# A redrawn step order for a graph layer, with diagonal matrices on GpSimd and source rows spread by TensorE

## The chip, the cores and the metric

The kernel runs on one core of one Trainium2 chip. The metric is the device time of one execution in microseconds (us), and the number for a kernel is the median of its runs. The core has TensorE (PE, matrix products into the accumulation memory PSUM), VectorE (DVE), ScalarE (ACT), GpSimd (POOL), SyncE (SP), which here only issues DMA transfers, and 16 DMA engines.

## The reference

Four layers work on x (2048 x 512, float32) and adj (2048 x 2048, nonnegative weights). Each adds its output to x and takes the normalized x, with negative entries cut, as its input. The change touches the first layer, the second one's end and the start of the fourth.

```python
# layer 0: two steps; A is a top-p softmax, R a normalized adjacency
S = S + eye(n);  R = S / clip(S.sum(axis=1, keepdims=True), 1e-12)
Xf, Xa = X, X
for s in range(2):
    A = adj_from_feats(Xa, W1, W2, W3)     # below
    Xf = R @ Xf
    Xa = A @ Xa
    Z = Z + (Xf @ U1s[s] + Xa @ U2s[s])
# adj_from_feats: logits = Xa W1 W2 (Xa W3)^T; of each row keep the largest
# entries whose softmax sums to 0.9, and take the softmax of these again
...
# layer 3: graph attention with 8 heads of 64, then an MLP
e = leaky_relu(e_src[:, :, None] + e_dst[:, None, :], 0.2)
att = softmax(where(adj > 0, e, NEG));  h = elu(att @ Wh)
```

Layer 1 is masked softmax attention over all 2048 rows. Layer 2 is attention over listed pairs.

## The kernel before, in words

One program runs phase after phase on one core: graph_phase (layer 0, from 0 to about 1584 us), project_phase (queries and keys of layer 1, to 1709 us), attention_phase (layer 1, to about 2273 us), a block for layer 2 that is not entered with these inputs beyond a branch, and gat_mlp_phase (layer 3, to the end). Rows are worked on in 16 tiles of 128 rows.

**graph_phase.** For each step s and tile i (written `what:s.i`):
- `scores` (PE, L911) makes the 128x2048 logits from a query tile and the keys KK; a query tile comes by DMA from q_dram into q_tile, which holds two of them.
- `max` (DVE, L614) takes the row's largest entry, and `exp` (ACT, L757) makes the softmax numerators into one of ten slots of g_prob.
- The top-p threshold is found by 21 rounds of bisection in each tile. DVE searches the tiles 1-4, 6-9, 11-13 and 15 in batches of up to four: a round (`rnd`) is one 128x2048 pass for each tile (L643) and a few ops on 128x4. ACT searches tiles 0, 5, 10, 14 alone, and part of tile 15's rounds, by passes `S` (L768) and `R` (L772) with five ops on 128x1 behind them. While DVE passes, GpSimd makes the two possible next trial values of the batch (`hl`, L584 and L585), so that DVE picks one of them.
- `mask` (DVE, L666) drops what lies under the threshold.
- Then PE turns the masked row (`tr`, L866) and multiplies it with the features (`mm`, L987); the result is turned (`turn`, L866), and multiplied with the weights: `kq` (L997) gives keys and queries of step 1, `uy` and `ue` (L1005, L1007) terms of the output. `kqe`, `uye` and `uee` are ACT's copies out of PSUM for them (L693).
- `rel` is the product of R with the features, one tile of 15.6 us on PE. It uses the transposed adjacency, and a diagonal matrix diag = identity x degree (`dg`, made by ACT at L833 before). There is one diag buffer, so `dg` waits for the `rel` before it (diag_used), and `rel` waits for diag_made.
- `addo` (GpSimd, L592) adds two 128x512 rows in step 1. `deg` (ACT, L718) sums adjacency rows.

Nothing is scheduled by a planner: the order of each engine's items is a table of strings, ORDER, one for PE, ACT, DVE, POOL and SP each, in the program itself, and each engine walks its own in order and waits on semaphores. SP's table orders the DMA issues. The seam between steps 0 and 1 is where step 1's keys depend on all of step 0's tiles: `kq` results go to DRAM (`kqout`) and come back (`kkin`, `q`) before the first `scores:1.0`; the first six tiles of scores of a step are computed in a row, the ramp.

**attention_phase** (L1150). Turns i = 0 to 19. At turn i PE makes the logits of tile i, transposes and applies the weights of tile i-1 (16 blocks, psO), and later turns transpose the rows of tile i-3 and multiply with the GAT weights (psM). ACT copies each of these out of PSUM in its own fixed order; `layer_norm_sqrt` (L72) are two tiny square roots per tile that DVE asks for between. Row groups of 512 give the GAT's source terms (src_T, 8x512, L1313), which go to src_dram.

**gat_mlp_phase** (L1796). For pair p of heads it needs for each head the source terms spread over 128 partitions: `load_source(p)` brings them from src_dram by a broadcasting DMA into e_source, and `raise_source(p)` (ACT, L1931) takes their exponential with src_bias. DVE then makes probabilities (L2017) from source, reach and edge, and PE multiplies them (L2048).

## Time and profile before

| | |
|---|---|
| median of 3 runs | 2709.21 us (2708.86 to 2711.81) |
| profiled execution | 2711.97 us |
| its span | 2710.2 us (1.8 us lie around it) |
| mean granted TensorE clock | 0.971 |

The profile is of one execution. Its span is cut below into stretches, with the busy time of each engine in each: "41.53 (x152)" is 41.53 us of work in 152 instructions. A row of the timeline gives the start, the length, the engine, the line, output and inputs, and in brackets the idle time of the engine before it and what ended that. Busy time alone does not name the bound: a stretch's bound is the engine that hardly idles, or the chain whose links wait on each other.

### The profile page before, as it was taken

The page shows a single profiled execution, that of the slowest core. Times are in us where ns is not written, and L with a number is a line of the kernel's source. Part 1 is how long each engine was busy: PE and PEld are TensorE (multiplying, and loading weights), DVE is VectorE, ACT ScalarE, POOL GpSimd, SP SyncE. Part 2 cuts the span into 40 slices and gives each one's busy share as a digit, 9 for nine tenths or more (in the row PEclk, how much of TensorE's full clock was granted, in tenths as well). Part 3 has the DMA queues.
Part 4 walks back from the last instruction along what each step waited for, and adds up shares of the span by engine and source line. Part 5 has one row for each costly group of instructions (what it writes and reads, how often), then busy time and mean ns, then how long its engine had stood idle before and what let it go on. Part 6 is the DMA issues. An engine that isn't in the chain of part 4 may idle for free. (4 is left out here: it accounts for less than half of the span.)

```text
span 2710.2 us, 23118 instructions
## 1 busy us (share of the span) xinstructions
PE 2489.5 (92%) x7880; PEld 1094.1 (40%) x7880; DVE 2148.1 (79%) x2437; ACT 1554.1 (57%) x2497; POOL 451.6 (17%) x276
## 2 busy tenths in 40 slices
PE   5899899888997999999989889999999995999999
PEld 3344344344453433444434444444444442222224
DVE  5899999999965999999999976355555554899883
ACT  6899999999417999998699411122222224021202
POOL 0332122245301321223346100000000000000000
PEclk9899899999998999999999999999999997999999
DMA  7323111110001342223220030332222222001202
GB/s 245 126 86 107 53 38 34 38 40 28 29 18 54 105 136 75 72 72 99 78 87 24 24 132 31 105 102 96 94 93 94 93 78 79 30 19 48 87 9 86
DMA packets 142156, 199.54 MB, mean 74 GB/s; under 512 B 14672, under 2 KB 89296, under 8 KB 136528
## 3 DMA queue, kind: packets, MB, share of 16 engines
q1 hardware_dynamic: 142032, 197.99, 22.5%
q8 instruction: 65, 1.06, 0.2%
q14 instruction: 59, 0.48, 0.1%
HBM read 151.61 MB, written 46.33 MB: 73 GB/s over the span
## 5 line engine op out<-in xcount | busy, mean ns | idle before, releaser
L643 DVE SCALAR_TENSOR_TENSOR g_junk<-g_prob,g_next_trial 128x2048 uint8<-128x2048 f32 x462 | 1096.4, 2373 | 15.5
L772 ACT ACTIVATE g_junk_act<-g_prob,g_neg_trial 128x2048 uint8<-128x2048 f32 x175 | 350.2, 2001 | 3.2
L768 ACT ACTIVATE g_junk_act<-g_prob,g_neg_trial 128x2048 uint8<-128x2048 f32 x175 | 350.0, 2000 | 2.3
L584 POOL TENSOR_SCALAR g_met_trial<-g_next_trial 128x4 f32<-128x4 f32 (+1 forms) x126 | 183.3, 1455 | 1005.2 <-DVE g_next_trial L649 696.0
L2017 DVE SCALAR_TENSOR_TENSOR e_prob<-e_source,reach,edge 128x2048 f32<-128x2048 f32 (+1 forms) x160 | 298.5, 1919 | 40.7 <-PE e_acc L2048 14.4
L987 PE MATMUL g_psum<-g_B,g_late_room 128*128 128x512 f32 x512 | 241.2, 619 | 32.4 <-ACT g_late_room L698 23.0
L2048 PE MATMUL e_acc<-e_prob,Wh 128*64 128x512 f32 x1024 | 231.0, 601 | 21.3 <-ACT Wh L1937 20.2
L987 PE MATMUL g_psum<-room,g_late_room 128*128 128x512 f32 x512 | 235.5, 607 | 9.7 <-ACT g_late_room L698 7.4
L585 POOL TENSOR_SCALAR g_next_trial<-g_next_trial 128x4 f32<-128x4 f32 (+1 forms) x126 | 235.0, 1865 | 9.0
L1404 PE MATMUL t_psO<-V,t_PT 128*128 128x512 f32 x512 | 230.0, 597 | 0.5 <-ACT t_PT L1313 0.5
L1385 PE MATMUL t_psL<-hT,Wh 128*128 128x512 f32 x512 | 222.5, 592 | 3.9 <-DVE room L1267 2.4
L942 PE MATMUL g_psum<-g_B,g_adj_T 128*128 128x512 f32 x512 | 222.7, 592 | 2.2 <-DMA g_adj_T<-in_adj_t_dram 2.2
L942 PE MATMUL g_psum<-room,g_adj_T 128*128 128x512 f32 x512 | 223.6, 595 | 0.0
L987 PEld LDWEIGHTS g_psum<-g_B,g_late_room 128*128 128x128 f32 x512 | 97.9, 198 | 149.2 <-issue 108.6
L942 PEld LDWEIGHTS g_psum<-room,g_adj_T 128*128 128x128 f32 x512 | 97.9, 191 | 123.8 <-issue 123.8
L1385 PEld LDWEIGHTS t_psL<-hT,Wh 128*128 128x128 f32 x512 | 97.0, 190 | 126.1 <-issue 122.8
L942 PEld LDWEIGHTS g_psum<-g_B,g_adj_T 128*128 128x128 f32 x512 | 97.1, 190 | 125.2 <-issue 121.3
L1246 DVE TENSOR_TENSOR t_x_rows<-t_x_rows,t_o_row 128x512 f32<-128x512 f32 x16 | 11.1, 692 | 170.4 <-ACT t_o_row L1343 170.4
L614 DVE TENSOR_REDUCE g_neg_max<-g_psum 128x1 f32<-128x2048 f32 x32 | 73.0, 2290 | 92.1 <-PE g_psum L911 91.6
L987 PEld LDWEIGHTS g_psum<-room,g_late_room 128*128 128x128 f32 x512 | 96.2, 195 | 121.9 <-issue 110.4
L2048 PEld LDWEIGHTS e_acc<-e_prob,Wh 128*64 128x64 f32 x1024 | 70.5, 138 | 179.4 <-issue 158.1
L1404 PEld LDWEIGHTS t_psO<-V,t_PT 128*128 128x128 f32 x512 | 94.4, 192 | 101.9 <-issue 100.9
(215 smaller groups left out, 3102.5 us busy)
## 6 DMA issues: line engine op xcount, KB each, us to landing
g_adj_T<-in_adj_t_dram SPq DMA_DIRECT2D x256, 128.0 KB, 2.4
room<-in_adj_dram SPq DMA_DIRECT2D x16, 1024.0 KB, 8.1
room<-in_adj_t_dram SPq DMA_DIRECT2D x16, 1024.0 KB, 6.0
g_late_room<-in_adj_dram SPq DMA_DIRECT2D x12, 1024.0 KB, 5.2
y<-g_late_room SPq DMA_DIRECT2D x32, 256.0 KB, 3.2
g_row_in<-y SPq DMA_DIRECT2D x32, 256.0 KB, 2.9
x<-t_x_rows SPq DMA_DIRECT2D x32, 256.0 KB, 2.6
e_source<-src SPq DMA_DIRECT2D x8, 1024.0 KB, 6.6
```

What stands on the lines that cost most here:

```text
L584: nc.gpsimd.tensor_scalar(met_trial[:, k % 2, 0:w], next_trial[:, k % 2, 0:w], hi, None, ALU.mult).then_inc(choices_set, 1)
L585: nc.gpsimd.tensor_scalar(next_trial[:, (k + 1) % 2, 0:w], next_trial[:, k % 2, 0:w], lo, None, ALU.mult)\
L614: nc.vector.tensor_reduce(neg_max[:, n:n + 1], L(i), AX.X, ALU.max, negate=True).then_inc(max_done, 1)
L643: chain(nc.vector.scalar_tensor_tensor(out=junk[:, :], in0=row, scalar=at[:, m:m + 1], in1=row, op0=ALU.is_ge, op1=ALU.mult, accum_out=mas ...
L768: chain(nc.scalar.activation(junk_act[:, :], row, ACT.Sign, bias=neg_trial[:, :], accum_out=balance[:, :]))
L772: chain(nc.scalar.activation(junk_act[:, :], row, ACT.Relu, bias=neg_trial[:, :], accum_out=excess[:, :]))
L942: mm = nc.tensor.matmul(bank, adj_T[:, m % RING, jj, :], rows[:, j, :], start=False, stop=(j == NT - 1))
L987: mm = nc.tensor.matmul(bank, PT[:, m % 2, jj * P:(jj + 1) * P], rows[:, j, :], start=(j == 0), stop=(j == NT - 1))
L1385: mm = nc.tensor.matmul(psL[:, c * 512:(c + 1) * 512], qT[:, k, i * P:(i + 1) * P], hT[:, k, c * 512:(c + 1) * 512], start=(k == 0), stop= ...
L1404: mm = nc.tensor.matmul(psO[:, :], PT[:, (j * CH + c) % 4, n * P:(n + 1) * P], V[:, m, :], start=(m == 0), stop=(m == NT - 1))
L2017: nc.vector.scalar_tensor_tensor(out=tile_of(q, j, e), in0=source[:, p % 2, e, lo:hi], scalar=reach[:, j, h:h + 1], in1=edge[:, j, lo:hi], ...
L2048: mm = nc.tensor.matmul(acc[use % RING][e * HID:(e + 1) * HID, :], head_rows(2 * p + e, j), tile_of(q, j, e)[:, c * C:(c + 1) * C], start= ...
```

## The change

Five things are changed.

1. The tables of all five engines are new. The kinds and numbers of items stay, except that DVE's batch of tile 15 in step 1 has 13 rounds where it had 14, and ACT's part of it 8 where it had 7. The first graph step's `inv:0.0` comes after 6 rounds (9 before).
2. All 32 `dg` items move from ACT's table to POOL's, between two `hl`. The order of waits (inverse_done, diag_used) stays.
3. "Direct keys": the last five tiles whose keys are computed (FETCHED = 11) have them copied by ACT from PSUM into both halves of KK; they used to go to DRAM and back. Their `kkin` items are gone.
4. Query tiles 2 and 3 of step 0 are loaded into kq_row, which is idle then; they used to wait until q_tile was free.
5. "Early sources": at turn NT (16) of attention_phase SP reads src_dram's first 1536 columns back into a row buffer; PE spreads the source rows of heads 0 and 1 by products of the rows with a column of ones-in-one-row (8 products of 512 columns) into PSUM banks that are then free; ACT takes the exponentials from PSUM. The broadcasting load and the exponential of the first pair leave gat_mlp_phase. ACT's square roots of the last rows stand at other places among its copies.

Lines of the code that moved, and what is new:

```diff
-    AHEAD, SLOTS, RAMP, STRAIGHT, EARLY = 4, 10, 6, 10, 8
+    AHEAD, SLOTS, RAMP, STRAIGHT, EARLY, FETCHED = 4, 10, 6, 10, 8, 11
...
+hl:0.0 hl:0.0 hl:0.0 hl:0.0 hl:0.0 hl:0.0 hl:0.0 dg:0.0 hl:0.0 hl:0.0 hl:0.0 hl:0.0 hl:0.0 dg:0.1 hl:0.0 hl:0.0 dg:0.2 hl:0.0
...
+                elif what == "dg":
+                    pool.wait_ge(inverse_done, 1)
+                    if related[s, i]:
+                        pool.wait_ge(diag_used, related[s, i])
+                    nc.gpsimd.tensor_scalar(diag[:, :], ident[:, :], degree[:, i:i + 1], None, ALU.mult).then_inc(diag_made, 1)
...
                 elif what == "kqe":
                     m = place[s, i]
...
+                    bank = psS[s_turn["kq", s, i] % 2]
+                    act.wait_ge(s_filled, f_turn["kq", s, i] + 1)
+                    act.wait_ge(scores_done, 2 * NT)
+                    for half in range(2):
+                        nc.scalar.copy(KK[half * A:(half + 1) * A, i * P:(i + 1) * P], bank[0:A, 0:P]).then_inc(kk_copied, 1)
+                    nc.scalar.copy(kq_row[A:2 * A, m % 2, :], bank[A:2 * A, 0:P]).then_inc(q_staged, 1)
...
-                    nc.scalar.activation(diag[:, :], ident[:, :], ACT.Copy, scale=degree[:, i:i + 1]).then_inc(diag_made, 1)
...
-                            pe.wait_ge(kk_in, 32 * NT)
+                            pe.wait_ge(kk_in, 32 * FETCHED)
+                            pe.wait_ge(kk_copied, 2 * (G + NT - FETCHED))
...
+                if i == NT:
+                    sp.wait_ge(ones_counted, NT)
+                    sp.wait_ge(src_out, 16 * (NT // T - 1))
+                    sp.dma_start(early_src, src_dram[:, 0:(NT - T) * P]).then_inc(src_back, 16)
...
+            act.wait_ge(pair_filled, 1)
+            nc.scalar.activation(first_pair[:, 0, :], psL[:, :], ACT.Exp, scale=1 - SLOPE, bias=src_bias[:, 0:1])
+            act.wait_ge(pair_filled, 2)
+            for c in range(CH):
+                nc.scalar.activation(first_pair[:, 1, c * 512:(c + 1) * 512], odd_banks[c][:, :], ACT.Exp, scale=1 - SLOPE,
+                                     bias=src_bias[:, 1:2])
...
+            def spread_source(h, c):
+                row = src_T[:, :] if c == CH - 1 else early_src[:, c * 512:(c + 1) * 512]
+                there = odd_banks[c][:, :] if h else psL[:, c * 512:(c + 1) * 512]
+                return nc.tensor.matmul(there, ident[0:HEADS, h:h + 1].broadcast_to([HEADS, P]), row, start=True, stop=True)
...
-            load_source(0)
...
-            raise_source(0)
```

Three places show how instructions are moved. **ACT in the opening of step 0**, before: exp:0.1 to exp:0.5 (L757) and the row sums `deg` (L718) between them, then the first search round of tile 0 (L766 to L774).

```order
L757 ACT_TABLE_LOAD
L757 ACTIVATE g_prob,g_total<-g_psum,g_neg_max 128x2048 x2
L718 ACTIVATE g_late_room,g_degree<-g_late_room 128x2048
L757 ACTIVATE g_prob,g_total<-g_psum,g_neg_max 128x2048 x2
L718 ACTIVATE g_late_room,g_degree<-g_late_room 128x2048
L757 ACTIVATE g_prob,g_total<-g_psum,g_neg_max 128x2048 x2
L766 ACTIVATE g_neg_trial<-g_total 128x1
```

After, the same place. L767 is exp, L728 the row sum, L778 and L782 the two passes of a search round:

```order
L767 ACT_TABLE_LOAD
L767 ACTIVATE g_prob,g_total<-g_psum,g_neg_max 128x2048
L728 ACTIVATE g_late_room,g_degree<-g_late_room 128x2048
L767 ACTIVATE g_prob,g_total<-g_psum,g_neg_max 128x2048
L776 ACTIVATE g_neg_trial<-g_total 128x1
L777 ACTIVATE g_goal<-g_total 128x1
L778 ACTIVATE g_junk_act,g_balance<-g_prob,g_neg_trial 128x2048
L782 ACTIVATE g_junk_act,g_excess<-g_prob,g_neg_trial 128x2048
L783 ACTIVATE g_above<-g_balance,g_n_column 128x1
L784 ACTIVATE g_lack<-g_above,g_goal,g_neg_trial 128x1
```

A whole search round of tile 0 now stands behind exp:0.1, and a second one behind exp:0.3; before, all six exps were done ahead of the first.

**PE at the seam**, before: the last mm of step 0 (the x8 row of L987), turn:0.15 (L866, g_late_room), ue:0.11 (L1007), kq:0.15 (L997), uy:0.12 and ue:0.12 (L1005, L1007 x8), then six tiles of step 1's scores (L911).

```order
L987 MATMUL g_psum<-room,g_late_room 128x512 x8
L866 MATMUL g_psum<-ident,g_late_room 128x128 x4
L1007 MATMUL g_psum<-g_U,g_prob 128x512 x4
L997 MATMUL g_psum<-g_prob,g_w 128x128 x4
L1005 MATMUL g_psum<-room,ident 128x512
L1007 MATMUL g_psum<-g_U,g_prob 128x512 x8
L911 MATMUL g_psum<-g_KK,g_q_tile 128x512 x24
L1005 MATMUL g_psum<-room,ident 128x512
```

After, with kq at L1019, scores at L933, uy and ue at L1027 and L1029:

```order
L1009 MATMUL g_psum<-room,g_late_room 128x512 x8
L884 MATMUL g_psum<-ident,g_late_room 128x128 x4
L1019 MATMUL g_psum<-g_prob,g_w 128x128 x4
L1027 MATMUL g_psum<-room,ident 128x512
L1029 MATMUL g_psum<-g_U,g_prob 128x512 x4
L933 MATMUL g_psum<-g_KK,g_q_tile 128x512 x24
L1027 MATMUL g_psum<-room,ident 128x512
L1029 MATMUL g_psum<-g_U,g_prob 128x512 x8
```

Between kq:0.15 and the scores only uy:0.15 is left; the uy and ue of tiles 11 and 12 went behind the scores.

**ACT at the end of attention_phase**, before: the last weights' exponential (L1339), the output of tile 14 (L1343), the sources of the third group (t_src_T), the square roots (L72), then the copies of turned rows and weights (L1313).

```order
L1339 ACTIVATE room,t_total<-room,t_neg_max 128x2048
L1343 ACTIVATE t_o_row<-t_psO,t_inv_total 128x512
L1313 COPY t_src_T<-t_psT 8x512
L72 ACT_TABLE_LOAD
L72 ACTIVATE t_rstd<-t_rstd 128x1 x2
L1313 COPY t_HT<-t_psT 128x512
L1313 COPY t_PT<-t_psT 128x512 x4
L1343 ACTIVATE t_o_row<-t_psO,t_inv_total 128x512
L1317 COPY Wh<-t_psM 128x4x128
L72 ACTIVATE t_rstd<-t_rstd 128x1 x2
L1313 COPY t_HT<-t_psT 128x512
```

After, where L1343 is the copy of turned blocks and L1380 the output:

```order
L1376 ACTIVATE room,t_total<-room,t_neg_max 128x2048
L1380 ACTIVATE t_o_row<-t_psO,t_inv_total 128x512
L1343 COPY t_src_T<-t_psT 8x512
L1343 COPY t_HT<-t_psT 128x512
L1343 COPY t_PT<-t_psT 128x512 x2
L72 ACT_TABLE_LOAD
L72 ACTIVATE t_rstd<-t_rstd 128x1
L1343 COPY t_PT<-t_psT 128x512
L72 ACTIVATE t_rstd<-t_rstd 128x1
L1343 COPY t_PT<-t_psT 128x512
L1380 ACTIVATE t_o_row<-t_psO,t_inv_total 128x512
L72 ACTIVATE t_rstd<-t_rstd 128x1
```

No square root stands ahead of the first copies of turned blocks any more; each is between two copies.

## Rows read from the trace of the kernel before

**Rows 1.** Windows: window, length, busy of PE PEld DVE ACT POOL, clock, DMA, GB/s

```profile
0.00:76.00 76.00, 41.53 (x152) 22.10 (x152) 40.61 (x111) 42.74 (x60) 0.68 (x6) 0.91 0.67 234
76.00:794.00 718.00, 653.21 (x1802) 304.89 (x1803) 688.97 (x760) 615.92 (x983) 207.16 (x126) 0.97 0.17 54
794.00:856.00 62.00, 50.51 (x156) 22.18 (x154) 13.56 (x6) 29.28 (x45) 0.00 (x0) 0.89 0.10 30
856.00:1560.00 704.00, 652.35 (x1705) 296.26 (x1706) 681.34 (x726) 604.80 (x959) 239.60 (x140) 0.97 0.25 77
2224.00:2290.00 66.00, 33.37 (x95) 15.81 (x93) 29.71 (x55) 18.46 (x37) 0.40 (x1) 0.77 0.25 93
```

**Rows 2.** Waits of DVE, 76 to 794 us: total, count, longest

```profile
DVE g_neg_max L614 <- PE g_psum L911: 8.4, 4, 2.5
DVE g_goal L625 <- ACT g_prob L757: 3.9, 1, 3.9
```

**Rows 3.** Waits of DVE, 856 to 1560 us

```profile
DVE g_neg_max L614 <- PE g_psum L911: 10.1, 4, 4.6
```

**Rows 4.** Timeline of the opening

```profile
53.97 5.86 PE L911 MATMUL g_psum<-g_KK,g_q_tile 64*128 64x512 f32 x16 [5.96 <-DMA g_q_tile<-q]
...
66.62 1.97 ACT L757 ACTIVATE g_prob<-g_psum,g_neg_max 128x2048 f32<-128x2048 f32 x1 [0.35 <-DVE g_neg_max L614]
...
73.48 2.29 DVE L614 TENSOR_REDUCE g_neg_max<-g_psum 128x1 f32<-128x2048 f32 x1 [6.89 <-PE g_psum L911]
...
76.09 2.35 DVE L643 SCALAR_TENSOR_TENSOR g_junk<-g_prob,g_next_trial 128x2048 uint8<-128x2048 f32 x1
```

**Rows 5.** ACT's groups by form, 100 to 700 us: busy, mean ns, idle before

```profile
L772 ACT ACTIVATE g_junk_act<-g_prob,g_neg_trial 128x2048 uint8<-128x2048 f32 x82 | 164.0, 2001 | 1.3
...
L774 ACT ACTIVATE g_lack<-g_above,g_goal,g_neg_trial 128x1 f32<-128x1 f32 x82 | 31.7, 387 | 2.7
...
L833 ACT ACTIVATE g_diag<-ident,g_degree 128x128 f32<-128x128 f32 x11 | 4.4, 400 | 0.3
```

**Rows 6.** Timeline of the seam between the two steps

```profile
793.78 1.09 PE L866 MATMUL g_psum<-ident,g_prob 128*128 128x128 f32 x8 [0.61 <-DVE g_prob L666]
...
830.85 4.49 DVE L614 TENSOR_REDUCE g_neg_max<-g_psum 128x1 f32<-128x2048 f32 x2 [36.93 <-PE g_psum L911]
...
853.79 2.29 DVE L614 TENSOR_REDUCE g_neg_max<-g_psum 128x1 f32<-128x2048 f32 x1 [2.69 <-PE g_psum L911]
...
856.40 2.38 DVE L643 SCALAR_TENSOR_TENSOR g_junk<-g_prob,g_next_trial 128x2048 uint8<-128x2048 f32 x1
```

**Rows 7.** Timeline of GpSimd and VectorE in a search round

```profile
86.12 2.39 POOL L584 TENSOR_SCALAR g_met_trial<-g_next_trial 128x4 f32<-128x4 f32 x1 [5.20 <-DVE g_next_trial L649]
...
1141.13 2.35 DVE L643 SCALAR_TENSOR_TENSOR g_junk<-g_prob,g_next_trial 128x2048 uint8<-128x2048 f32 x1
...
1141.43 3.17 POOL L592 TENSOR_TENSOR g_late_room<-g_late_room,g_row_in 128x512 f32<-128x512 f32 x1 [2.53 <-ACT g_late_room L693]
...
1143.53 3.23 DVE L643 SCALAR_TENSOR_TENSOR g_junk<-g_prob,g_next_trial 128x2048 uint8<-128x2048 f32 x1
```

**Rows 8.** Timeline from the end of the attention to the GAT's start

```profile
2230.88 1.12 PE L1362 MATMUL t_psT<-ident,room 128*128 128x128 f32 x4 [4.80 <-ACT t_HT L1313]
...
2231.79 5.72 PE L1404 MATMUL t_psO<-V,t_PT 128*128 128x512 f32 x8
...
2237.78 3.60 PE L1404 MATMUL t_psO<-V,t_PT 128*128 128x512 f32 x8
...
2256.71 5.29 PE L1375 MATMUL t_psM<-t_w,t_HT 128*128 128x512 f32 x8 [4.15 <-ACT t_HT L1313]
...
2269.82 0.57 ACT L1313 COPY t_src_T<-t_psT 8x512 f32<-8x512 f32 x1 [2.33 <-PE t_psT L1362]
...
2283.17 3.90 ACT L1931 ACTIVATE e_source<-e_source,src_bias 128x2048 f32<-128x2048 f32 x2 [10.28 <-DMA e_source<-src]
...
2285.21 6.88 DVE L2017 SCALAR_TENSOR_TENSOR e_prob<-e_source,reach,edge 128x2048 f32<-128x2048 f32 x3 [12.92 <-ACT e_source L1931]
```

342 lines of the change are left out of this document (192 added, 150 removed).

## The prediction, as it was put on record

> **What bounds the kernel now.** I read the views in this order: the windows, DVE's waits, the timelines at the places where DVE or PE stands idle, and last ACT's groups and GpSimd's ops. In the windows the reader is to see which engine has no room left. From 76 to 794 us DVE is busy 689.0 of 718 us, and from 856 to 1560 us 681.3 of 704, while PE has 653.2 and 652.4, ACT 615.9 and 604.8 [rows 1]. So the graph layer is bound by DVE's search, and only two things change its time: DVE's own work and DVE's gaps. Its gaps are few. In step 0 it waits four times for PE's scores, 8.4 us in all, and once 3.9 us for ACT's exp [rows 2]. In step 1 it waits 10.1 us for scores, of which 2.7 end at 853.8 us in the ramp, so 7.4 lie in the search [rows 3, 6]. At the opening its longest idle is 6.9 us, and the seam between the steps costs it 36.9 us in a row [rows 4, 6]. After the graph the bound is PE, apart from the stretch from 2224 to 2290 us, where PE is busy 33.4 of 66 us at a mean clock of 0.77 and no engine is near full [rows 1]: a chain from engine to engine, in which each wait counts in full.
>
> **The change part by part.**
>
> *Diagonals off ACT.* 32 ops of 0.40 us go [rows 5]: 12.8 us of ACT's time. ACT has 102 and 99 us to spare in the two stretches [rows 1], so by itself this is worth nothing; it pays only where DVE waited for ACT, which is counted below.
>
> *Diagonals on GpSimd.* GpSimd has room: its first `hl` op took 2.39 us and it had idled 5.20 us before [rows 7]. A diagonal placed in that idle costs the search nothing in time of the queue, if PE has used the old one. What it may cost is the neighbour. No row shows a 128x128 op of GpSimd beside a DVE pass. The nearest rows are `addo`, 128x512 with two inputs: it ran from 1141.43 to 1144.60, and the DVE pass beside it took 3.23 us where the one before took 2.35 [rows 7], so 0.88 us more. The other end is nothing: beside the `hl` ops passes take 2.35 us all the same. A diagonal reads a quarter of the columns and one of two inputs, an eighth of addo's reading: 0.88 / 8 = 0.11, rounded up to 0.13 for its write. 31 of them lie beside the search: **+4.1 us**, with 0 and 31 x 0.88 = 27 as the ends. I take the small value, as the op is small.
>
> The rows say that GpSimd's op and DVE's pass slow each other. The Trainium skill, GPSIMD Engine Reference, section 8 (Key points), says why this edit could be a bad one: GpSimd shares its SBUF interfaces with VectorE, which conflicts with DVE instructions that have two SBUF inputs, and DVE is about twice as fast at elementwise work. The trace agrees as to the addo pass. By its section 3.1, some 1.03 cycles an element, 128 columns would be held for an estimate of 0.11 us each, 3.4 us in all for 31, against the 4.1 of the sum.
>
> *The opening.* DVE's first search pass stands at 76.09 us, behind its last max at 73.48, which waited 6.89 us for scores that waited 5.43 us for a query tile; the tile before waited 5.96 [rows 4]. The early load of query tiles 2 and 3 takes those waits away. But the pass also needs exp 1 to 4, and ACT's new order puts two search rounds of tile 0 ahead of exp:0.4. A round is two passes of 2.00 us and five small ops of 0.39 [rows 5], 5.95 and with the gaps 6.1 us. Before, exp:0.4 ended at 66.62 + 1.97 = 68.6 [rows 4]. 68.6 + 2 x 6.1 = 80.8, and about a microsecond for a row sum that now stands ahead too, less what was idle: 81.8, first pass at 82.2. **+6.1 us**. The other end is 0, if ACT gets to its rounds earlier since the scores come some 5 us earlier.
>
> *The search of step 0.* exp:0.9 now stands behind fewer of ACT's ops (three diagonals and a copy less), and `rele` of later tiles are later: I take the 3.9 us wait as gone, **-3.9**. Of the 8.4 us of waits for scores I let 3 stay: for tiles 14 and 15 PE has 10.9 and 4.5 us less to do ahead of them in the new table (item costs as in the timeline, rel 15.6, mm 3.6), but DVE also asks three rounds earlier, and for tile 11 PE has more; **-5.4**, with 0 and -8.4 as ends. DVE's own work in step 0 is the same. So the last mask ends at 793.75 + 6.1 - 3.9 - 5.4 = 790.5.
>
> *The seam.* From the last mask to the first max are 37.1 us [rows 6]. PE's part of it is the last tr and mm, turn, and kq:0.15, and then the way of the keys through DRAM, which ran hidden beneath uy:0.12 and ue:0.12, 7.0 us of PE work. With keys copied straight to KK, three copies of about 0.3 us under uy:0.15 (4.5 us) replace that, and ue:0.11 (3.6 us) is behind the scores too. The scores then begin about 27 us after the mask, where they took 35: -8.3. The ramp gives some back: ACT's table has one more round between exp:1.0 and exp:1.4, +6.1. **-2.2**; ends: +6 (PE waits for ACT's copies as long as it did for the DMA) and -8.3 (the round hides). PE falls to a lower clock there either way (0.89 mean [rows 1]).
>
> *Step 1.* DVE has one single-tile round less, 2.35 us and 0.6 of small ops: **-3.0**; ACT has one more, hidden by its 99 us. The 7.4 us of waits for scores: rel:1.0 and others stand behind the scores in the new table; I let 1 stay, **-6.4**, ends 0 and -7.4.
>
> Graph layer: 6.1 - 3.9 - 5.4 - 2.2 - 3.0 - 6.4 + 4.1 = **-10.7 us**.
>
> *The end of the attention.* Two PE waits of 4.80 and 4.15 us come from ACT's square roots (a table load and two roots that wait for DVE) ahead of the copies; each time PE then runs at half clock, 5.72 and 5.29 us for 8 matmuls that take 3.60 at the high one [rows 8]. Moved between later copies, they block nothing. First place: 4.80 + 5.72 - 3.60 = 6.9. Second: 4.15 + 1.69 = 5.8, of which about 1 stays as a wait for the keep_heads copy: 4.9. So the copy of the last sources, 2269.82 + 0.57 = 2270.4 before [rows 8], ends at 2258.6. **-11.8**. From that copy to the first DVE pass of the GAT it took 2285.21 - 2270.4 = 14.8 us: the way to DRAM, back as a broadcast, and an exponential of 3.90 us [rows 8]. Now: two PE spreads behind it, 0.86 us at the low clock, and then ACT's exp of head 0 and four blocks for head 1, 3.9 us, but the first half can start earlier than the last only from pair_filled, so all of it counts; then the end of the block, put at 1.25 us (an estimate, from two ends of blocks in the timeline), and about 2 us for src_bias and amp and reach, which are late too: 8.3 us in all, so DVE starts at 2266.9. **-6.5**, together -18.3. The ends: if PE's eight products and ACT's five exps hold up the chain by their whole 7 us more, -11; if the barrier is all that is left, -20. The GAT itself stays as it is, PE-bound.
>
> Sum: -10.7 - 18.3 = -29.0. The profiled execution took 2711.97 us, 2.8 above the median; 2709.2 - 29.0 = **2680** as the median.
>
> **The rivals.**
>
> *A. Only the tail pays.* The graph layer's terms are small and of both signs, and the new order can put a wait in wherever it takes one out; DVE's waits for scores go elsewhere. 2709.2 - 18.3 = 2691. For it: DVE is already at 96%, with 23 us free in 704. Against: one round less is sure.
>
> *B. The graph pays more.* The opening costs nothing (6.1), the diagonals cost nothing (4.1), and the last waits for scores go (4): 2680 - 14 = 2666.
>
> *C. Each diagonal costs the search as much as an addo.* 27 - 4 = 23 to 27 us more: about 2705, the same. For it: what counts may be that the op is there, not its size. Against: the addo row reads eight times as much. The rule of the Trainium skill's GPSIMD Engine Reference, section 8, would come to this at its strongest.
>
> *D. GpSimd's queue is held back; slower.* A `dg` waits for diag_used, that is for PE to have used the last diagonal. Behind it in the same queue stands the next `hl`, and DVE cannot pick a trial without it, so PE's lateness goes straight into the search. It decides once PE is later than the 5.20 us of idle [rows 7]. 32 diagonals with a mean stall of one pass, 2.35 us, are +75: 2680 - 4 + 75 = 2751. A stall of 0.9 us each would already make no gain. Against: the `dg` stand many rounds apart where PE is ahead; the tightest, dg:0.9, I put at about 1 us of slack.
>
> *E. The new tail doesn't do what it says:* PE's spreads wait for the read-back and delay the last sources, and the DVE start stays at 2285: 2698.
>
> **How the numbers follow.** Forecast 2680: 0.50, with its own range 2672 to 2688. B (2666) 0.15. A (2691) 0.19. E (2698) 0.03. C (2705) 0.07. D (slower) 0.06. A measurement of this kernel tells about 0.2% from no change, so faster means under 2703.8 and slower over 2714.6. Faster: 0.50 + 0.15 + 0.19 + 0.03 = 0.87; the same: C, 0.07; slower: D, 0.06. The range runs from 2662, B and 4 us for its bounds, to 2702: it holds the forecast, A, B and E, and leaves out C and D, 0.13, with what B and A may lie outside.
>
> **What the profile after would show.** The first DVE search pass at about 82 us (opening); the last mask of step 0 at about 790, and no 3.9 us wait for exp; the first max of the ramp about 29 us behind it and the first pass of step 1 at about 851; DVE's waits for scores under 5 us in sum; DVE passes beside a diagonal of 2.4 to 2.6 us (over 3 is C), and no wait of DVE for GpSimd's trial values (many are D); the sources' last copy at about 2270 - 22 = 2248 by the clock of the new run, counting the graph's gain, and DVE's first GAT pass at about 2256. The prediction is wrong if the opening or the ramp costs far more than a round of ACT, if a `dg` waits for PE, or if the early sources come late.

## The result, and the profile after

The changed kernel took 2699.13 us (median of 6 runs, 2693.80 to 2703.46) against 2709.03 (6 runs, 2707.23 to 2711.81): a ratio of 0.9958, 95% interval 0.9945 to 0.9971, some 11 us faster. Forecast were 29 us less, 2680. The kernel did get faster, but by little more than a third of what was forecast: the prediction was wrong in its size, and, as the experiments show, in its mechanism for the graph layer.

The profiled execution after has a span of 2697.0 us, 13.2 less than before. Where they lie is best read at seven milestones that both traces have. Times are from the start, in us. A last pass is dated by its last record, the read-out of its sum. The amp exponential (ACT, an op on 128x128) stands right behind the copy of the last sources; the last column is what the prediction had for the stretch.

| milestone | before | after | length before | after | forecast change of the length |
|---|---|---|---|---|---|
| first search pass, step 0 | 76.1 | 81.6 | | +5.5 | +6.1 |
| last pass, step 0 | 790.9 | 790.1 | 714.8 | 708.5 | -9.3 and half of +4.1 |
| first pass, step 1 | 856.4 | 853.1 | 65.5 | 63.0 | -2.2 |
| last pass, step 1 | 1556.7 | 1552.8 | 700.3 | 699.7 | -9.4 and half of +4.1 |
| amp exponential (end of attention) | 2272.4 | 2257.3 | 715.7 | 704.5 | -11.8 |
| first GAT pass | 2285.2 | 2271.3 | 12.8 | 14.0 | -6.5 |
| end | 2710.2 | 2697.0 | 425.0 | 425.7 | 0 |

The opening, the seam and the square roots came near their forecast. Three terms did not: step 1 gained 0.6 us and not 7, the early sources lost a microsecond and did not gain 6.5, and step 0's gain is less sure than one profile shows (below). The windows of the profile after, with the columns of [rows 1]:

```profile
0.00:76.00 76.00, 43.62 (x152) 22.41 (x152) 40.35 (x109) 51.31 (x73) 0.81 (x6) 0.91 0.68 240
76.00:794.00 718.00, 654.78 (x1817) 306.44 (x1818) 689.75 (x762) 607.58 (x970) 191.81 (x137) 0.97 0.17 53
794.00:856.00 62.00, 40.55 (x115) 16.81 (x113) 16.84 (x11) 36.15 (x52) 2.33 (x2) 0.78 0.04 12
856.00:1560.00 704.00, 662.27 (x1742) 301.68 (x1742) 679.02 (x724) 599.13 (x941) 270.69 (x160) 0.97 0.26 79
2224.00:2290.00 66.00, 52.62 (x161) 20.54 (x161) 41.87 (x57) 32.25 (x88) 0.40 (x1) 0.79 0.18 62
```

In step 1 VectorE is busy 679.0 us of 704 and PE 662.3. The second number is 17 us from the first, where it was 29 before [rows 1]: ten microseconds of PE's work left the seam (50.51 to 40.55) and stand in step 1 now (652.35 to 662.27). The prediction named PE's share and drew nothing from it.

VectorE's waits in step 0 (76 to 794 us) in the profile after, against [rows 2]. The exp wait of 3.9 is gone; the 5.0 are the opening:

```profile
DVE g_neg_max L624 <- PE g_psum L933: 5.7, 4, 2.2
DVE g_goal L635 <- ACT g_prob L767: 5.0, 1, 5.0
```

And in step 1 (856 to 1560 us), against [rows 3], where 7.4 us of the 10.1 lay in the search:

```profile
DVE g_neg_max L624 <- PE g_psum L933: 8.8, 5, 3.8
```

All 8.8 us lie in the search now. The waits that the new order took out at scores 1.9 and 1.10 are there again at 1.11 and 1.13, 3.84 and 3.16 us. Both steps together wait 14.5 us for scores, where the prediction had under 5. The opening after, by the timeline, against [rows 4]:

```profile
67.48 6.32 PE L933 MATMUL g_psum<-g_KK,g_q_tile 64*128 64x512 f32 x16 [4.97 <-ACT g_prob L767]
83.18 7.23 PE L942 MATMUL g_psum<-g_U,g_prob 128*128 128x512 f32 x13 [9.38 <-ACT g_prob L767]
```

```profile
81.21 0.17 DVE L635 TENSOR_SCALAR g_goal<-g_total 128x4 f32<-128x4 f32 x1 [5.04 <-ACT g_prob L767]
81.42 0.17 DVE L639 TENSOR_SCALAR g_next_trial<-g_total 128x4 f32<-128x4 f32 x1
81.62 2.35 DVE L653 SCALAR_TENSOR_TENSOR g_junk<-g_prob,g_next_trial 128x2048 uint8<-128x2048 f32 x1
```

The waits for query tiles are gone and waits for ScalarE's exps stand in their place, for VectorE and, at 83.18, for PE: its B products (L942) need the banks of the ramp's scores, and so exp:0.5.

A diagonal beside the search, VectorE's timeline first, then GpSimd's:

```profile
144.30 2.35 DVE L653 SCALAR_TENSOR_TENSOR g_junk<-g_prob,g_next_trial 128x2048 uint8<-128x2048 f32 x1
...
146.69 2.35 DVE L653 SCALAR_TENSOR_TENSOR g_junk<-g_prob,g_next_trial 128x2048 uint8<-128x2048 f32 x1
```

```profile
144.32 2.73 POOL L596 TENSOR_SCALAR g_diag<-ident,g_degree 128x128 f32<-128x128 f32 x1
```

The pass takes 2.35 us with the diagonal beside it for its whole length, and every pass of this trace over 2.5 us has an `addo` beside it. In this direction there is no price; in the other one there is, as the diagonal takes 0.61 us at its shortest and 2.73 beside a pass.

The two places of PE behind the square roots, against 5.72 us after a wait of 4.80 and 5.29 us after one of 4.15 [rows 8]:

```profile
2223.18 3.70 PE L1452 MATMUL t_psO<-V,t_PT 128*128 128x512 f32 x8 [0.29 <-ACT t_PT L1343]
2242.66 3.70 PE L1418 MATMUL t_psM<-t_w,t_HT 128*128 128x512 f32 x8 [0.73 <-ACT t_HT L1343]
```

The waits are down to 0.29 and 0.73 us, and PE's granted clock is 1.00 in both places, where it was 0.63 and 0.69 before.

The tail after: PE's spreads (L1424) around the turn of the last sources (L1405), then ScalarE, then VectorE, against [rows 8]:

```profile
2251.16 3.23 PE L1424 MATMUL t_psL<-room,ident 8*128 8x512 f32 x6
2254.33 1.01 PE L1405 MATMUL t_psT<-ident,t_src 128*8 128x128 f32 x4
2255.27 2.07 PE L1424 MATMUL t_psO<-room,ident 8*128 8x512 f32 x2
2257.14 1.91 PE L1424 MATMUL t_psM<-room,ident 8*128 8x512 f32 x2
2258.85 1.91 PE L1424 MATMUL t_psT<-room,ident 8*128 8x512 f32 x2
2260.55 1.91 PE L1424 MATMUL t_psL<-t_src_T,ident 8*128 8x512 f32 x2
2262.26 1.91 PE L1424 MATMUL t_psT<-t_src_T,ident 8*128 8x512 f32 x2
```

```profile
2255.43 0.57 ACT L1343 COPY t_src_T<-t_psT 8x512 f32<-8x512 f32 x1 [3.58 <-PE t_psT L1405]
...
2262.50 1.97 ACT L1392 ACTIVATE room<-t_psL,src_bias 128x2048 f32<-128x2048 f32 x1 [4.67 <-PE t_psL L1424]
...
2267.97 7.26 ACT L2007 ACTIVATE Wh<-Wh,amp 128x64 f32<-128x64 f32 x30 [1.20 <-PEq L1180]
```

```profile
2271.33 15.93 DVE L2086 SCALAR_TENSOR_TENSOR e_prob<-room,reach,edge 128x2048 f32<-128x2048 f32 x7 [14.56 <-issue]
```

The copy of the sources ends at 2256.0, 14.4 us sooner than the 2270.4 of before. From there to the first GAT pass it is 15.3 us, where it was 14.8. A pair of spread matmuls has a pitch of 1.7 us at a granted clock of 0.50, the 1.2 GHz level. And VectorE starts 3.4 us after ScalarE has begun in the same phase, waiting for nothing that the trace names.

### The profile page after: what moved, and what is told of

It is laid out like the page before. It is cut to its first block and busy times, and to the rows that moved or that the text cites. A ratio compares the mean times of both kernels' runs of the same rounds, so it can differ in the third digit from the quotient of the medians.

```text
span 2697.0 us, 23142 instructions
## 1 busy us (share of the span) xinstructions
PE 2499.4 (93%) x7896; PEld 1097.3 (41%) x7896; DVE 2146.0 (80%) x2432; ACT 1554.2 (58%) x2487; POOL 468.6 (17%) x308
## 5 line engine op out<-in xcount | busy, mean ns | idle before, releaser
L782 ACT ACTIVATE g_junk_act<-g_prob,g_neg_trial 128x2048 uint8<-128x2048 f32 x176 | 352.2, 2001 | 3.8
L778 ACT ACTIVATE g_junk_act<-g_prob,g_neg_trial 128x2048 uint8<-128x2048 f32 x176 | 352.4, 2002 | 2.5
L589 POOL TENSOR_SCALAR g_met_trial<-g_next_trial 128x4 f32<-128x4 f32 (+1 forms) x126 | 148.2, 1176 | 840.5 <-DVE g_next_trial L659 565.6
L1009 PE MATMUL g_psum<-room,g_late_room 128*128 128x512 f32 x512 | 236.6, 610 | 12.5 <-ACT g_late_room L708 8.8
L2086 DVE SCALAR_TENSOR_TENSOR e_prob<-e_source,reach,edge 128x2048 f32<-128x2048 f32 (+1 forms) x128 | 225.0, 1812 | 20.7 <-PE e_acc L2117 11.1
L1276 DVE TENSOR_TENSOR t_x_rows<-t_x_rows,t_o_row 128x512 f32<-128x512 f32 x16 | 11.1, 692 | 161.3 <-ACT t_o_row L1380 161.3
L708 ACT COPY g_late_room<-g_psum 128x512 f32<-128x512 f32 x136 | 76.7, 586 | 104.9 <-PE g_psum L884 103.2
```

Of the source, the lines that this page charges most:

```text
L589: nc.gpsimd.tensor_scalar(met_trial[:, k % 2, 0:w], next_trial[:, k % 2, 0:w], hi, None, ALU.mult).then_inc(choices_set, 1)
L778: chain(nc.scalar.activation(junk_act[:, :], row, ACT.Sign, bias=neg_trial[:, :], accum_out=balance[:, :]))
L782: chain(nc.scalar.activation(junk_act[:, :], row, ACT.Relu, bias=neg_trial[:, :], accum_out=excess[:, :]))
L1009: mm = nc.tensor.matmul(bank, PT[:, m % 2, jj * P:(jj + 1) * P], rows[:, j, :], start=(j == 0), stop=(j == NT - 1))
L2086: nc.vector.scalar_tensor_tensor(out=tile_of(q, j, e), in0=source_of(p, e)[:, lo:hi], scalar=reach[:, j, h:h + 1], in1=edge[:, j, lo:hi], ...
```

## The experiments

All times are medians with the ratio to the kernel before in the same session; the changed kernel stands at 2699.1, ratio 0.9958. One kernel's runs spread over some 10 us, and a ratio's interval is 0.0010 to 0.0018 each way, so ratios within 0.002 of each other are not told apart. The traces tell more; their stretches, in us, are put together here (first: first pass of the search; step 0 and step 1: first to last pass; tail: last pass of step 1 to the amp exponential; start: from there to the first GAT pass):

```
run                     first  last of 0  step 0  seam   step 1  tail   start
before                  76.1   790.9      714.8   65.5   700.3   715.7  12.8
after                   81.6   790.1      708.5   63.0   699.7   704.5  14.0
e1_tail                 78.5   793.6      715.1   65.5   700.2   703.7  12.4
e2_graph                83.6   798.6      715.0   61.5   698.4   715.9  11.8
e3_sqrt                 75.2   789.0      713.8   65.4   700.0   703.6  13.2
e4_exps_first           66.4   789.6      723.2   62.9   697.1   703.7  11.8
e5_scores_early         83.9   795.2      711.3   62.9   699.8   707.0  14.2
e6_dg_act               82.8   796.4      713.6   61.4   701.8   703.9  11.8
e7_exps_inv             67.0   790.2      723.2   63.0   698.9   707.2  13.5
e8_pair_order           84.2   794.0      709.8   61.4   702.0   703.9  10.0
e9_no_branch            84.0   794.8      710.8   61.4   704.7   704.4   9.8
e10_rel_half            81.1   790.5      709.4   61.6   690.5   705.5  11.8
e11_old_tables_dg_pool  70.1   779.4      709.3   65.3   696.0   706.0  14.0
e12_old_tables          68.4   781.5      713.1   65.4   699.5   703.8  12.5
e13_best                69.3   786.1      716.8   66.3   695.9   706.1  12.2
e14_rel_later           66.7   790.0      723.3   61.5   701.0   707.0  13.7
e15_keys_dram           81.8   790.6      708.8   62.9   698.3   705.0  14.1
e16_open_early          71.3   802.0      730.7   61.3   701.1   704.8  11.9
e17_three_edits         68.0   776.6      708.6   65.4   696.1   705.9  12.6
```

### Which half pays

e1_tail is the kernel before with the new attention_phase and gat_mlp_phase, e2_graph the changed kernel with the old ones. e3_sqrt is the kernel before with ScalarE's loop alone changed: the square roots move, and with them one copy of PE's weighted rows (`keep_heads`) from turn 16 to turn 17.

```diff
-                if 0 <= i - 2 < NT:
+                if 0 <= i - 2 < NT and i < NT:
...
+                if i == NT + 1:
+                    layer_norm_sqrt(nc, act, rstd, sqrt_asked, sqrt_done, 2 * (i - 2))
+                    keep_heads(r - 1)
...
+                        if i == NT and 1 <= c <= 2:
+                            layer_norm_sqrt(nc, act, rstd, sqrt_asked, sqrt_done, 2 * (i - 2) + c - 1)
```

> The kernel before with only the change's fifth part: early sources, spreads on PE, square roots moved. In the profile after, the copy of the last sources ended 10.5 us earlier relative to the graph layer's end, but VectorE's first GAT pass came no sooner behind that copy than before (15.3 against 14.8 us). Theory 1 (only the square roots pay): 2709 - 10 = 2699. Prediction as recorded (roots and early sources pay): 2691. Theory 3 (the tail pays only together with the new tables): 2709.

> The changed kernel with the tail of the kernel before: only the tables, the diagonals on GpSimd, the direct keys and the early query tiles. The profile after had the last mask of step 1 at 1555.6 us, 3.9 before that of the kernel before. Theory 1: 2709 - 4 = 2705. Prediction as recorded: -10.7, 2698. Rival (the graph part is worth nothing or costs): 2709 or more.

> The kernel before with nothing but ScalarE's square roots of the last rows moved among its copies. Theory 1: this is the whole gain of the tail, 2699, and the run equals e1_tail within 2 us. Rival (the early sources carry it): the two PE waits of 4.80 and 4.15 us go, but 2704 at best, 5 us above e1_tail.

Measured: e1 2698.21 (0.9944), e2 2711.64 (0.9998, 0.9987 to 1.0009), e3 2697.01 (0.9942). The tail alone gives all of the gain, the square roots give all of the tail's, and the whole graph part is worth nothing. The rows show the same: the tail goes from 715.7 to 703.6 us, and the start is 12.8 to 13.2 without early sources and 12.4 with them in e1 (14.0 after; why these differ is told at the start of the GAT).

### The opening and step 0

e4_exps_first moves two search rounds in ScalarE's table; e7_exps_inv also moves the inverse and the first diagonal (which has to follow it, else GpSimd's queue and VectorE's search wait for each other); e14_rel_later is e7 with two items of PE swapped; e16_open_early is e14 with ScalarE's first copies of B products (`Be`) moved.

```diff
-deg:0.5 exp:0.1 S:0.0 R:0.0 exp:0.2 deg:0.6 exp:0.3 deg:0.7 S:0.0 R:0.0 exp:0.4 exp:0.5
+exp:0.1 deg:0.5 exp:0.2 exp:0.3 deg:0.6 exp:0.4 exp:0.5 deg:0.7 S:0.0 R:0.0 S:0.0 R:0.0
...
-rel:0.1 scores:0.6
+scores:0.6 rel:0.1
...
-exp:0.5 deg:0.7 S:0.0 R:0.0 S:0.0 R:0.0 deg:0.8 deg:0.9 Be:1.0 S:0.0 R:0.0 Be:0.0 Be:1.1
+exp:0.5 S:0.0 Be:1.0 R:0.0 Be:0.0 S:0.0 Be:1.1 R:0.0 deg:0.7 deg:0.8 deg:0.9 S:0.0 R:0.0
```

> The changed kernel with ScalarE's two search rounds of tile 0 moved behind exp:0.5 in the opening; nothing else. Theory 1 (the opening is on VectorE's path): first search pass at about 75 us in place of 81.6, and the end 6 us earlier than the changed kernel, 2693. Rival (ScalarE or PE take it back later in step 0): the first pass is early, but the last mask of step 0 stays at 793 us and the time at 2699.

> e4_exps_first with the inverse of the degrees back behind the ninth search round (it is behind the sixth after) and the first diagonal behind GpSimd's tenth pair. In e4 VectorE started its search 15 us earlier, and then waited 8.8 us at the inverse for the last row sum, and 3 us each for scores 6, 10, 12, 15. Theory 1 (in step 0 PE, fed by ScalarE, is as much the bound as VectorE): the 8.8 us go and come back as longer waits for scores; last pass of step 0 at 789 to 790 us, time as e4. Rival (the inverse was the bound of e4): last pass at 781 us and 2689.

> e7 with one swap in PE's table: scores:0.6 ahead of rel:0.1, as before the change. In e7 VectorE began at 67 us and waited 10.3 us for scores:0.6, which stood behind all 32 B products, rel:0.0 and rel:0.1 in a run of PE without a gap. Theory 1 (PE's order there is what the new table lost): the wait shrinks from 10.3 to under 1 us, and last pass of step 0 comes at 780 to 785 us in place of 790; time 2690. Rival (it comes back at scores 0.10 to 0.15, as PE has the same work to do before them): last pass at 788 to 790, 2698.

> e14 with ScalarE's first copies of B products (Be:1.0, Be:0.0, Be:1.1) one or two ahead, as before the change: in e7 PE waited 9.9 us at B:1.1 for them. Theory 1 (PE's gapless run from B:1.0 to rel:0.2 sets step 0, and its start is set by ScalarE): PE's run and the last pass come 5 us earlier than in e14. Rival (VectorE or ScalarE is the bound by then): same as e14.

Measured: e4 2697.34 (0.9948), e7 2699.38 (0.9953), e14 2699.97 (0.9961), e16 2704.23 (0.9978). VectorE began its search 15 us earlier in e4, and the last pass of step 0 stayed at 789.6. One wait follows the other. In e4 it is the inverse, from VectorE's timeline:

```profile
135.03 0.17 DVE L682 TENSOR_SCALAR g_degree<-g_degree 128x16 f32<-128x16 f32 x1 [8.77 <-ACT g_late_room L728]
```

In e7 that is gone, and scores:0.6 is late:

```profile
228.82 2.29 DVE L624 TENSOR_REDUCE g_neg_max<-g_psum 128x1 f32<-128x2048 f32 x1 [9.87 <-PE g_psum L933]
```

In e14 scores:0.6 is in time, and scores 0.7 and 0.8 are late, by 8.8 us together; the last pass is at 790.0:

```profile
246.26 2.29 DVE L624 TENSOR_REDUCE g_neg_max<-g_psum 128x1 f32<-128x2048 f32 x1 [2.46 <-PE g_psum L933]
264.74 2.29 DVE L624 TENSOR_REDUCE g_neg_max<-g_psum 128x1 f32<-128x2048 f32 x1 [6.33 <-PE g_psum L933]
```

So e14's expectation by my theory (780 to 785) fell, and its rival held: PE runs from B:1.1 on, from 87 us to 300, with no gap of more than a microsecond, and whatever order it takes, the same work stands ahead of the same scores. e16 shows the slope. My edit made PE wait 17.4 us at B:0.2:

```profile
110.06 2.93 PE L943 MATMUL g_psum<-g_U,g_prob 128*128 128x512 f32 x3 [17.36 <-ACT g_c_row L704]
```

PE then reached rel:0.0 at 206.5 us, 11.1 later than e14, and the last pass of step 0 came at 802.0, 12.0 later. Here a delay of PE in the opening passes to the end of step 0 about one for one; a gain of 15 us for VectorE does not pass at all. (e16 delays some of ScalarE's own items too, so the 12 us are not PE's alone by this run.)

The other traces say the same. In all twelve runs with the new tables the last pass of step 0 comes 593 to 598 us after PE has reached rel:0.0, while VectorE's first pass lies anywhere from 66.4 to 84.2 us. And it is when PE gets there that the new order spoils. With early query tiles PE reached rel:0.0 at 188.2 to 190.6 us in the four runs with the old tables. With the new ones it was 196.8 after and 194.8 even in e4, where VectorE began soonest: in e4 PE waited 9.94 us at B:1.1 for ScalarE's copies, which stand behind row sums and search rounds there; in e12 its longest wait for them was 2.86.

### Step 1

e5_scores_early swaps two pairs of PE's table; e10_rel_half leaves out half of the matmuls of every rel product:

```diff
-rel:1.7 scores:1.11
+scores:1.11 rel:1.7
...
-rel:1.10 scores:1.13
+scores:1.13 rel:1.10
...
-                        for jj in range(PART):
+                        for jj in range(1, PART):
```

> The changed kernel with two pairs swapped in PE's table: scores:1.11 ahead of rel:1.7, scores:1.13 ahead of rel:1.10. In the profile after, VectorE waits 3.84 us for scores:1.11 and 3.16 us for scores:1.13 behind these rel products. Theory 1 (these waits are what is left of step 1's gain): both go, step 1's search (first pass to last, 699.7 us after, 700.3 before) gets 7 us shorter, time about 2692. Rival (PE is as tight as VectorE in step 1): the waits move to later scores or masks and the time stays at 2699.

> The changed kernel with half of the matmuls with the transposed adjacency left out of each rel product (8 of 16, about 7 us of PE for each of 32); nothing else is touched. Theory 1 (PE is as much the bound of the graph layer as VectorE): VectorE's waits for scores vanish, the search of step 0 goes from 708 to 714 us (after and its graph alone) to 700, step 1's from 699 to 691, together some 15 to 20 us less, 2680. Rival (VectorE alone is the bound, as the prediction had it): both searches stay within 2 us, the seam and the ramp likewise, 2697.

Measured: e5 2703.96 (0.9970), e10 2689.22 (0.9923). In e5 both waits are gone, and at scores:1.15 VectorE waits instead, where it had waited 0.6 us:

```profile
1417.31 2.29 DVE L624 TENSOR_REDUCE g_neg_max<-g_psum 128x1 f32<-128x2048 f32 x1 [4.95 <-PE g_psum L933]
```

Step 1 takes 699.8 us, as after. VectorE also waited 3.1 us in six waits for GpSimd's trial values. With less PE work (e10) no wait for scores is left in step 1, and it takes 690.5, 9.2 less. So in step 1 PE's work is a bound beside VectorE's. This came although PE's granted clock fell to 0.89 in step 1 (0.97 after) with its work:

```profile
856.00:1560.00 704.00, 559.54 (x1421) 250.72 (x1422) 688.33 (x741) 600.51 (x944) 244.30 (x160) 0.89 0.27 79
```

In step 0, where theory 1 had 700, the halved products brought nothing clear (709.4 beside 708.5 to 715.0 in the six profiles with the same tables). VectorE still waited 6.6 us for scores there, and PE waited longer for ScalarE's copies and exps instead (its three largest kinds of wait between 197 and 790 us are 30.6, 27.3 and 14.6 us, against 26.5, 8.8 and 4.3 after). So in step 0 ScalarE, which feeds PE, is part of what holds the end. Which of the three would have to be shortened first was not tried.

### The diagonals, the query tiles, the new order

e6_dg_act puts the diagonals back on ScalarE. e12_old_tables has the changed kernel's code with the old tables (diagonals on ScalarE), e11_old_tables_dg_pool the same with the diagonals on GpSimd.

```diff
-                    nc.gpsimd.tensor_scalar(diag[:, :], ident[:, :], degree[:, i:i + 1], None, ALU.mult).then_inc(diag_made, 1)
+                    nc.scalar.activation(diag[:, :], ident[:, :], ACT.Copy, scale=degree[:, i:i + 1]).then_inc(diag_made, 1)
```

> The changed kernel with the 32 diagonals back on ScalarE, each at the point of its table that the clock had reached when GpSimd made it. Prediction as recorded: GpSimd's diagonals cost VectorE's passes 4.1 us, so 4 us come back less what ScalarE's 12.8 us cost. Theory 1 (diagonals on GpSimd cost VectorE nothing, the trace after has the passes at 2.35 us beside them; ScalarE is nearly full in step 0): 2699 to 2706, as ScalarE's items get 12.8 us later where it has little room. Rival (no engine notices): 2699.

> The changed kernel's code with the tables of the kernel before, the diagonals moved to GpSimd at the same points of time (pairs of GpSimd's table), and the five loads of keys that the direct keys replace left out. Against e12 it shows the diagonals alone. Theory 1 (a diagonal on ScalarE costs step 0 and 1 where ScalarE feeds PE, and on GpSimd nothing; e6 against after was 8 us): e12 less 4 to 8 us. Prediction as recorded (4.1 us dearer on VectorE's passes, nothing saved by ScalarE): e12 plus 4.

> The same with the diagonals left on ScalarE: the old tables with direct keys, early query tiles and the new tail. Against e1_tail (2698) it shows direct keys and early query tiles without the new order. Theory 1: the early query tiles bring the first pass of the search 5 us forward and PE takes that back; the direct keys shorten the seam by 0 to 3 us (the way through DRAM ran beneath 7.0 us of PE work that stays in this order): 2695 to 2698. Rival (the keys are worth the 8 us that the prediction gave them): 2690.

Measured: e6 2707.52 (0.9986), e11 2687.00 (0.9919), e12 2691.05 (0.9941, 0.9923 to 0.9958). The rival of e12 (2690) came nearer than its theory 1, but for another reason than the rival's: the seam stayed at 65.4 us, and what brings the time is the early query tiles, which theory 1 had PE take back. These four cross:

```
                        diagonals on ScalarE   on GpSimd
old tables              e12  0.9941            e11    0.9919
new tables              e6   0.9986            after  0.9958
```

Down a column, the new order costs 0.0045 and 0.0039, 12 and 11 us. Between e11 and after it is step 0's end, 10.7 us later, and step 1, 3.7 longer, less the seam's 2.3. Along a row, GpSimd's diagonals are worth 0.0022 and 0.0028, 6 and 8 us. The intervals of e11 and e12 overlap, and the traces decide for step 1 alone. There the old tables take 699.5 to 700.3 us in all four profiles with the diagonals on ScalarE and 695.9 to 696.1 in all three with them on GpSimd, and VectorE's waits for scores from 860 to 1540 us shrink from 6.0 us and more (e12 first) to 2.2 to 2.4 (e11 second):

```profile
DVE g_neg_max L619 <- PE g_psum L933: 6.0, 3, 4.2
DVE g_neg_max L624 <- PE g_psum L933: 2.2, 2, 1.5
```

PE's own waits for ScalarE in that window are 36 to 42 us with the diagonals on ScalarE and 31 without. Two of the four microseconds go again in the tail, which is 706.0 to 706.1 in these three and 703.6 to 703.8 in e1, e3 and e12; why was not found. Step 0 gets 3.8 us shorter from e12 to e11, but e13, with e11's tables, took 716.8, at a mean clock of 0.96 from 76 to 794 us where e11 and e17 had 0.98; so no gain in step 0 is shown. The prediction had the diagonals at +4.1 and their leaving ScalarE at nothing. Two more windows of the kernel before show what the means over the steps (616 of 718, 605 of 704) hid, ScalarE full for a quarter of step 0 and for the first 290 us of step 1:

```profile
200.00:370.00 170.00, 152.16 (x402) 68.26 (x401) 159.66 (x162) 161.95 (x254) 33.05 (x28) 0.94 0.24 73
860.00:1150.00 290.00, 275.77 (x679) 121.11 (x680) 278.83 (x284) 277.25 (x436) 83.35 (x54) 0.98 0.32 98
```

The early query tiles in the old tables bring the first pass from 78.5 (e1) to 68.4 us (e12), and the last pass of step 0 from 793.6 to 781.5. By the medians that is 7 us, by the ratios (0.9944 and 0.9941) hardly one. The traces speak for the former: PE reaches rel:0.0 at 195.9 to 198.8 us in the three runs of the old tables without early query tiles, and at 188.2 to 190.6 in the four with them. In the new tables ScalarE's two early rounds turn the same edit into a first pass 5.5 us later.

### Direct keys and the seam

e15_keys_dram sets FETCHED to 16 and gives SP its five `kkin` back.

> The changed kernel with all keys through DRAM again (FETCHED = 16), the five loads put back right behind their stores. In the old tables the direct keys did nothing to the seam (65.4 us in e12, 65.5 in e1). Theory 1: with only uy:0.15 (4.5 us of PE) left ahead of the scores, the way through DRAM is bare, and the seam gets 3 to 6 us longer than after's 61.4 to 63.0. Rival (no effect either): 61 to 63 us.

Measured: 2700.77 (0.9974, 0.9964 to 0.9985; 12 runs), which is not told apart from the changed kernel's 0.9958 (to 0.9971), and a seam of 62.9 us. The seam with direct keys is 61.3 to 63.0 in the new tables, and 65.3 to 66.3 in the old ones, where it is 65.4 to 65.5 without them. Theory 1 fell: the direct keys are worth nothing at the seam in either, and the seam's 2 to 4 us are the new order's.

### The start of the GAT

e8_pair_order moves the last spread of head 0 ahead of three of head 1's and lets ScalarE follow block by block. e9_no_branch leaves out the skipped block of layer 2 with its branch.

```diff
-            spread_source(1, 1)
-            pe.wait_ge(t_emptied, len(fills) - 1)
-            spread_source(1, 2)
-            pe.wait_ge(t_emptied, len(fills))
-            spread_source(0, 3).then_inc(pair_filled, 1)
+            pe.wait_ge(t_emptied, len(fills))
+            spread_source(0, 3).then_inc(pair_filled, 1)
+            pe.wait_ge(m_emptied, NT)
+            spread_source(1, 1).then_inc(pair_filled, 1)
+            spread_source(1, 2).then_inc(pair_filled, 1)
```

> The changed kernel with PE's last spreads in another order: the last columns of head 0 right behind the copy of the last sources, and ScalarE's exponentials of head 1 block by block as PE makes them. ScalarE's last exponential then ends about 2 us earlier. Theory 1 (the chain spreads, exponentials, end of the phase is what VectorE waits for): first GAT pass 2 us sooner behind the copy of the sources (13.5 in place of 15.3), 2697. Rival (VectorE's start is held by its own arrival in the new phase, 3.3 us after ScalarE's first op there): also 2 us sooner, since that is counted from the phase's start; if neither, the start stays.

> The changed kernel without the block of layer 2 that these inputs skip: no load of the count, no branch. In the profile after, ScalarE's first GAT op began 1.2 us after its last exponential and VectorE's first pass 3.4 us after that, waiting for nothing that the profile shows. Theory 1 (the jump over the skipped block costs VectorE's start, and the early sources laid it bare): VectorE's first pass comes with ScalarE's first op or within 1 us of it, 3 us less, 2696. Rival (it is the first pass itself or something else in the new phase): the 3.4 us stay, only the branch's own part of a microsecond goes.

Measured: e8 2696.46 (0.9943), start 10.0 us; e9 2697.91 (0.9953), start 9.8. Neither time is clear of the 0.9958 of the changed kernel, so only the traces speak.

The start has to be compared with care, as PE's granted clock moves it. In the runs where it had fallen to 0.50 before the copy of the last sources was through (after, e5, e7, e11, e14, e15) ScalarE's exponential of head 0 came 6.4 to 6.5 us behind that copy, and the start is 13.5 to 14.2 us. Where it fell one or two microseconds behind the copy (e1, e4, e6, e10, e12, e16) they are 4.3 to 4.7 and 11.8 to 12.5. e8 belongs to the second kind, so its order of spreads is worth 2 us (10.0 for 11.8), as expected; e9 belongs to the first, so its 9.8 stands against 14.0. In e9 VectorE's first pass comes with ScalarE's first op:

```profile
2275.07 1.06 ACT L2002 ACTIVATE Wh<-Wh,amp 128x64 f32<-128x64 f32 x4 [0.27 <-PEq L1175]
```

```profile
2275.09 6.88 DVE L2081 SCALAR_TENSOR_TENSOR e_prob<-room,reach,edge 128x2048 f32<-128x2048 f32 x3 [10.21 <-PEq L1175]
```

Its ScalarE begins 0.3 us after its last exponential and its VectorE with it, where after it was 1.2 and 4.6. The way past the skipped block, the load of the count and the branch, costs 4.3 us at VectorE. In the kernel before this lay beneath the transfer of the sources. What in it takes VectorE 3.4 us longer than ScalarE was not tried; in e15 ScalarE too took 4.3 us, for reasons that the trace doesn't show.

### The parts that pay, alone

e13_best is e11 with e8's order of spreads. e17_three_edits is the kernel before with the square roots moved, the early query tiles and the diagonals on GpSimd, and nothing else: no new order, no direct keys, no early sources.

> e11 (old tables, diagonals on GpSimd, direct keys, early query tiles, new tail) with the spreads in e8's order. Expected 2687 - 2 = 2685 to 2686, first GAT pass about 10 to 12 us behind ScalarE's amp exponential (14.0 in e11). If the old tables' advantage were chance in one session, 2695 or more.

> The kernel before with three edits only: the square roots moved, the query tiles 2 and 3 loaded early, the diagonals on GpSimd. No direct keys, no early sources, no new order. Theory 1 (the rest of the change is worth nothing or costs): 2687, as e11. Rival (direct keys and early sources pay in this setting): 2692 or more.

Measured: e13 2686.66 (0.9913), with a start of 12.2 us where e11 has 14.0, and e17 2682.92 (0.9907, 0.9890 to 0.9923; 4 runs), 14 us (by the ratios) to 16 (by the medians) faster than the whole change. e17 and e11 (0.9919) are not told apart, so direct keys and early sources are worth nothing that shows, and are not shown to cost anything. VectorE's waits in step 0 of e17 (60 to 780 us) are of this size:

```profile
DVE g_neg_max L625 <- PE g_psum L934: 5.6, 3, 2.0
DVE g_goal L636 <- ACT g_prob L768: 2.0, 1, 2.0
```

## Why the prediction was wrong, point by point

**The bound of the graph layer: wrong, and the root of the larger part of the error.** "Only two things change its time: DVE's own work and DVE's gaps." By e2 all of the 10.7 us that this was to bring are missing. The prediction's windows had PE at 93% in step 1, and finer ones have ScalarE at 161.95 of 170 us and 277.25 of 290. e7, e14 and e5 show that a gap of VectorE that is closed opens again behind later scores (in e4, behind the last row sum), e10 that with less PE work the waits of step 1 do go, and e16 that a delay of PE passes to the end of step 0.

**Step 1, -6.4 for waits and -3.0 for a round: wrong.** Measured -0.6 for both (700.3 to 699.7). The waits moved and grew from 7.4 to 8.8 us, and so took half of the saved round; VectorE's comparisons (L655), 1.1 us longer in sum, took a third.

**Step 0, -9.3: half right.** The exp wait went. Of the waits for scores 8.4 became 5.4 in the search (5.7 with the window's edge), and not 3. The length is 708.5 in the profile after, but 715.0 in e2 and 711 in the mean of the six with these tables, a gain of 4 and not 9. The forecast was worked out from VectorE's gaps alone, and the time of step 0's end goes with PE's start on rel:0.0.

**The opening, +6.1: right in size** (+5.5), and by its mechanism, exp:0.4 behind two rounds. But it does not end in the sum: VectorE's start is not what the step's end hangs on (e4). What counts in the opening is when PE gets through its B products.

**The seam, -2.2: right in size** (-2.5), wrong in its reason. It had the direct keys shorten the way to the scores; e15 has the same seam without them.

**The diagonals, +4.1: wrong in sign.** The term took an eighth of what an `addo` costs a pass, and the passes beside diagonals take 2.35 us, so it is nothing; and ScalarE's relief, put at nothing by the mean of its share, is worth 6 to 8 us by the ratios, of which the traces show 4 in step 1, less 2 in the tail. The Trainium skill's rule (GPSIMD Engine Reference, section 8, Key points: shared SBUF interfaces) is seen here on VectorE's side at the addo rows alone, 3.23 for 2.35 [rows 7], and beside a diagonal on GpSimd's side, 2.73 us for 0.61. The addo has two inputs and the diagonal one; which of size and inputs makes the difference was not tried.

**The square roots, -11.8: right.** -11.2 after and -12.1 in e3, by the two waits of PE and its half clock behind them [rows 8].

**The early sources, -6.5: wrong.** Two terms were mis-sized. From the copy of the sources to ScalarE's first exponential the forecast had 0.86 us, for two spreads "at the low clock"; it took 6.5. A spread is a pair of matmuls, 0.86 is the pitch of one pair at the high clock and 1.7 at the low one, and three spreads that the forecast had hidden ran ahead of those two. VectorE's start behind ScalarE's had "about 2 us", for other reasons, and took 3.4, a price that no row of before showed, as it was covered. The exponentials (4.3 us for 3.9) and the end of the block (1.2 for 1.25) were right in size. The four terms of the forecast add up to 8.0 us, where it went on with 8.3.

**The rivals.** The rival that only the tail pays (2691) is the nearest in kind, and was given 0.19: the graph part is worth nothing in e2. It was off by the early sources. Of the rival on GpSimd's queue one half is there: the diagonals did wait for PE, 105 us in all in the profile after,

```profile
L596 POOL TENSOR_SCALAR g_diag<-ident,g_degree 128x128 f32<-128x128 f32 x32 | 56.4, 1763 | 105.5 <-PE g_psum L958 105.4
```

but VectorE never waited for a trial value there. Its waits for them are 2 to 3 us in e7, e14 and e5, and e16, where PE was 11 us late, had one of 8.6: the price that this rival named comes once PE is late enough.

**The base.** The sum was made against a profiled execution of 2711.97 us and then taken from the median, as it should be. Of the 13.2 us that the two profiles differ by, 2.8 are that execution's own.
